# The first feed-forward tiles moved into the last attention step, with a shorter transpose of the score maxima

## The diff under test

Six things are changed.

- The maxima of a step (128 partitions x 16) go through one transpose to 16 rows of 128 instead of four to 4 rows of 512, and ScalarE copies 16 x 128 instead of 4 x 512.
- Tiles 0 and 1 of each feed-forward part are computed in units 5 and 7 of the last attention step, tile 0 in bank 4 and tile 1 in bank 5.
- In the feed-forward ticks ScalarE takes the gelu before the tick's other items, and TensorE's `back` stands before the tick's items.
- The gate's exponential moves from ScalarE to GpSimd, as a power of e.
- In the opening, the exponential's two partition halves share bank 6, and each round has one addition on VectorE and one copy on ScalarE over 128 partitions instead of two over 64.
- There, the splitting of the first layer's weights moves from GpSimd to VectorE, in thirds, and the wait for the scaled row stands before the sign operation.

```diff
@@ hidden tiles
+def hidden_bank(s):
+    return 5 if s == 1 else 4
...
-                if what == "m" and u == 0 and s < tiles:
+                if what == "m" and u == 0 and EARLY <= s < tiles:
                     hidden(l, s)
...
+                    if s == STEPS - 1 and u in (5, 7):
+                        hidden(l, (u - 5) // 2)
+                if what == "m" and u == 1 and s >= 2:
+                    back(l, s - 2)
                 for key in todo[tick]:
                     work(*key)
-                if what == "m" and u == 1 and s >= 2:
-                    back(l, s - 2)
@@ hidden: waits
-                if n > 0:
-                    pe.wait_ge(f_free, n)
+                if n > 0 and s != 1:
+                    pe.wait_ge(f_free, n - 1 if s == EARLY else n)
@@ ScalarE
+                if what == "m" and u == 0 and s < EXPERTS[l] * B * FT:
+                    gelu_tile(l, s)
                 for key in todo[tick]:
                     work(*key)
-                if what == "m" and u == 0 and s < EXPERTS[l] * B * FT:
-                    gelu_tile(l, s)
@@ gate: ScalarE, then GpSimd
-                    act.activation(tmp4[:, 1, :, :], tmp4[:, 0, :, :], ACT.Exp).then_inc(cw_exp, 1)
+                    pool.tensor_tensor(tmp4[:, 1, :, :], euler[:, :, :], tmp4[:, 0, :, :], ALU.pow).then_inc(cw_exp, 1)
@@ maxima
-                    for t in range(TT):
-                        ins = pe.transpose(bank[0:4, 128 * t:128 * t + 128], negmax[:, (STEPS * l + i) % 2, t, :], ident[:, :])
+                    ins = pe.transpose(bank[0:16, 0:128], negmax[:, (STEPS * l + i) % 2, :, :].rearrange("p h t -> p (h t)"), ident[:, :])
...
-                    act.activation(mrow[:, m % 2, :], bank[0:4], ACT.Copy).then_inc(misc_free, 1)
+                    act.activation(mrow[:, m % 2, :], bank[0:16, 0:128], ACT.Copy).then_inc(misc_free, 1)
@@ opening: exponential
-                for z in range(2):
-                    h = half(z)
-                    dve.wait_ge(exp_ev, 2 * r + z + 1)
-                    dve.tensor_tensor(EM[h, r % 2].rearrange("p x b j -> p (x b) j"), EX[h, r % 2].rearrange("p x b j -> p (x b) j"),
-                                      one[h, :].unsqueeze(1).broadcast_to([D, 4, D]), ALU.add).then_inc(exp_add, 1)
+                dve.wait_ge(exp_ev, r + 1)
+                dve.tensor_tensor(EM[:, r % 2].rearrange("p x b j -> p (x b) j"), EX[:, r % 2].rearrange("p x b j -> p (x b) j"),
+                                  one[:, :].unsqueeze(1).broadcast_to([128, 4, D]), ALU.add).then_inc(exp_add, 1)
@@ opening: weights, now on VectorE, three thirds for each of three pieces
+            def low_third(n, k):
+                hi, lo, rows, low, src = weights(n)
+                dve.wait_ge(raw_hi, n + 1)
+                high, at = (hi if low.start == 0 else hi[64:low.stop]), slice(C * k, C * k + C)
+                ins = dve.tensor_tensor(lo[:, at], src[low][:, at], high[:, at].bitcast(F32), ALU.subtract)
+                if k == 2:
+                    ins.then_inc(raw_lo, 1)
```

More of the change, by code:

```diff
@@ L1 @@
 from contextlib import ExitStack
+import math
 import numpy as np
@@ L36 @@
 ROUNDS = DEGREE - 1 + SQUARINGS
+EARLY = 2
 EBASE = [sum(EXPERTS[:l]) for l in range(LAYERS + 1)]
@@ L281 @@
     "PE": dict(ym=0, l0=0, ln1=0, ln2=0, qk=0, tok=0, v=0, max=0, proj=0, gate=0, warm=0),
-    "ACT": dict(ym=0, scale=0, root=1, ln1=0, ln2=0, qk=0, tok=0, max=0, split=0, bias=0, wg=0, gexp=0),
+    "ACT": dict(ym=0, scale=0, root=1, ln1=0, ln2=0, qk=0, tok=0, max=0, split=0, bias=0, wg=0),
     "DVE": dict(add=0, inverse=0, stats1=0, stats2=0, mean1=0, mean2=0, v=0, proj=0, out=0, turn=0, warm=0, var=0, root=0, centre=0, fin=0,
                 gate=0, weigh=0),
-    "POOL": dict(mean1=1, mean2=1, ln1=1, ln2=1, qk=1, out=1, proj=1, tok=1, root=3, split=1, centre=1, fin=1, wg=1,
+    "POOL": dict(gexp=0, mean1=1, mean2=1, ln1=1, ln2=1, qk=1, out=1, proj=1, tok=1, root=3, split=1, centre=1, fin=1, wg=1,
                  ones=0, vones=0),
@@ L360, in hm @@
             return ((HQ, HMv, HQ, HMq) if EXPERTS[l] == 1 else (HQ, HMv, HQ0, HMw))[b]
-        mrow = W1[0][96:100, 4, 0:2 * N].rearrange("p (z n) -> p z n", z=2)
+        mrow = W1[0][96:112, 4, 0:256].rearrange("p (z n) -> p z n", z=2)
         here = [o_rest]
@@ L382, in build @@
         neghalf = rest("neghalf", [128, H])
+        euler = rest("euler", [128, TT, 4])
         xn = rest("xn", [128, TT, C + 64])
@@ L396, in build @@
         qkcol = rest("qkcol", [126, QT, 2])
-        negmax = rest("negmax", [128, 2, TT, 4])
+        negmax = rest("negmax", [128, 2, 4, TT])
         rsum = rest("rsum", [128, 16])
@@ L750, in place_max @@
                     row = HALF * (i // 2) + QROW
-                    sp.dma_start(QK[row:row + 1, s % 4, 0, i % 2, :].bitcast(F32),
-                                 mrow[i:i + 1, m % 2, :].bitcast(F32)).then_inc(mrow_in[m % 2], 16)
+                    sp.dma_start(QK[row:row + 1, s % 4, 0, i % 2, :].bitcast(F32).rearrange("o (t n) -> o t n", t=TT),
+                                 mrow[TT * i:TT * i + TT, m % 2, :].bitcast(F32)).then_inc(mrow_in[m % 2], 16)
             def load_rows(kind, l, b):
@@ L872, in _ @@
                 root_pair(j)
-                for slot, kind, *args in BACKGROUND:
-                    if kind == "split" and slot == j:
-                        low_weights(*args)
             pool.tensor_tensor(rootd[D:128, :], roots[D:128, LEAD:LEAD + D, 0], unit4[D:128, :], ALU.mult).then_inc(diag_ready, 1)
@@ L959, in work @@
                     low_weights(i)
+                elif kind == "gexp":
+                    pool.wait_ge(logits, i + 1)
+                    pool.tensor_tensor(tmp4[:, 1, :, :], euler[:, :, :], tmp4[:, 0, :, :], ALU.pow).then_inc(cw_exp, 1)
+                    pool.wait_ge(cw_exp, i + 1)
                 elif kind == "wg":
+                    pool.memset(euler[:, :, :], math.e).then_inc(pool_done, 1)
+                    pool.wait_ge(pool_done, pool_step())
                     pool.wait_ge(wg_hi, 3)
@@ L1026, in column @@
                     step()
+                if 0 <= t < D - 1:
+                    dve.wait_ge(g_scaled, t + 1)
                 dve.wait_ge(spread_done, j + 1)
@@ L1032, in column @@
                     return
-                if t >= 0:
-                    dve.wait_ge(g_scaled, t + 1)
                 dve.wait_ge(dve_done, signed)
@@ L1068, in skew_turn @@
                 dve.wait_ge(up_ready, 1)
-                for z in range(2):
-                    dve.scalar_tensor_tensor(out=Up[half(z)].rearrange("p b j -> p (b j)"), in0=ps[half(z), 6 + z, 0:2 * D], scalar=-1.0,
-                                             in1=Up[half(z)].rearrange("p b j -> p (b j)"), op0=ALU.mult, op1=ALU.add).then_inc(skew_sum, 1)
+                dve.scalar_tensor_tensor(out=Up[:, :, :].rearrange("p b j -> p (b j)"), in0=ps[:, 6, 0:2 * D], scalar=-1.0,
+                                         in1=Up[:, :, :].rearrange("p b j -> p (b j)"), op0=ALU.mult, op1=ALU.add).then_inc(skew_sum, 1)
             for j in range(D + LEAD):
@@ L1083, in _ @@
                         add_unit(args[0] + 1)
+                    if kind == "split" and slot == j:
+                        low_third(*args)
             dve.wait_ge(diag_ready, 1)
@@ L1111, in negmax_unit @@
                 h = 2 * half + pair
-                dve.tensor_reduce(negmax[:, m % 2, t, h:h + 1], ps[:, row_bank(l, s, i), :],
+                dve.tensor_reduce(negmax[:, m % 2, h, t:t + 1], ps[:, row_bank(l, s, i), :],
                                   AX, ALU.max, negate=True).then_inc(a_free, 1)
@@ L1355, in skew_spread @@
             def skew_spread():
-                act.wait_ge(skew_sum, 2)
+                act.wait_ge(skew_sum, 1)
                 sc = 2.0 ** -SQUARINGS
[L1359 to L1362, removed]
+                for i, x in enumerate((sc, -sc)):
+                    ins = act.activation(EX[:, 0, i], Up[:, :, :], ACT.Copy, scale=x / DEGREE)
+                ins.then_inc(exp_ev, 1)
                 for i, x in enumerate((sc, -sc)):
@@ L1371, in exp_copy @@
                 k = 1.0 / (DEGREE - 1 - r) if r < DEGREE - 1 else 1.0
[L1372 to L1375, removed]
+                act.wait_ge(exp_mm, 2 * r + 2)
+                act.activation(EX[:, (r + 1) % 2].rearrange("p x b j -> p (x b j)"), ps[:, 6, 0:4 * D], ACT.Copy, scale=k).then_inc(exp_ev, 1)
             def row_copy(l):
@@ L1479, in work @@
                     return
-                if kind == "gexp":
-                    act.wait_ge(logits, i + 1)
-                    act.activation(tmp4[:, 1, :, :], tmp4[:, 0, :, :], ACT.Exp).then_inc(cw_exp, 1)
-                    return
                 bank = ps[:, 7, :]
@@ L1541, in gelu_tile @@
                     act.wait_ge(g_lo, n - 1)
-                act.activation(g32[:, n % 2, :], ps[:, 4, :], ACT.Gelu if l == 1 else ACT.Gelu_apprx_tanh,
```

(19 more changed lines are left out.)

## The program it belongs to

```python
def _L0_cond_ref(x, cond, P, W, b):           # rotation
    U, _ = jnp.linalg.qr(P)                   # P is 288 x 64
    R = expm(skew(silu(cond) @ W.T + b))      # 64 x 64 for each sequence
    z = x @ U
    return x + (z @ R - z) @ U.T

def layer(x, c):                              # L1, L2 (layer-normed q, k), L3
    sh_a, sc_a, g_a, sh_m, sc_m, g_m = split(silu(c) @ W_ada + b_ada, 6)
    h = layernorm(x) * (1 + sc_a) + sh_a
    q, k, v = heads(h @ W_qkv + b_qkv)        # 16 heads of 18
    x = x + g_a * (softmax(q @ k.T / sqrt(18)) @ v @ W_proj + b_proj)
    h = layernorm(x) * (1 + sc_m) + sh_m
    return x + g_m * (gelu(h @ W1 + b1) @ W2 + b2)   # 288 -> 1152 -> 288

# L3: sum over 4 experts e of cw[e] * (gelu(h @ W1[e] + b1[e]) @ W2[e] + b2[e]),
# cw = softmax over the top 2 of h @ w_gate, 0 for the others
```

## Baseline

| | us |
|---|---|
| median of three runs | 1967.41 (1962.33 to 1976.23) |
| profiled execution | 1970.8, span 1969.0 |
| TensorE matmuls busy | 1757.8 (89%) |
| VectorE busy | 1187.5 (60%) |
| ScalarE busy | 946.6 (48%) |
| GpSimd busy | 564.5 (29%) |

### Profiler output for the unedited kernel

How to read it: one execution, slowest core, us unless ns; L and a number is a source line. 1 busy time by engine, 2 the same in 40 slices (tenths; PEclk the granted TensorE clock), 3 DMA queues, 4 the chain that set the end, 5 groups by cost and what they waited for, 6 DMA issues and landing times.

```text
span 1969.0 us, 28260 instructions
## 1 busy us (share of the span) xinstructions
PE 1757.8 (89%) x9982; PEld 1142.4 (58%) x9982; DVE 1187.5 (60%) x2584; ACT 946.6 (48%) x1668; POOL 564.5 (29%) x565
## 2 busy tenths in 40 slices
PE   5665899998997889898899889999898899999998
PEld 2333444433786644443368664443367798888897
DVE  7882777773554667667436557777435555555554
ACT  2332476657354457766745247576743322222221
POOL 4432222214454233332435222221522201101000
PEclk9998799998998979999899999998989999999999
DMA  7101333331001223323100223333101000100000
GB/s 244 68 2 41 105 105 90 93 111 46 10 1 40 85 63 87 98 63 113 55 11 1 85 54 102 101 97 109 37 6 50 19 25 19 43 10 28 1 25 25
DMA packets 70476, 116.53 MB, mean 59 GB/s; under 512 B 14819, under 2 KB 29843, under 8 KB 70047
## 3 DMA queue, kind: packets, MB, share of 16 engines
q1 hardware_dynamic: 70336, 114.72, 19.4%
HBM read 83.46 MB, written 30.73 MB: 58 GB/s over the span
## 4 chain that ended last, share of the span: by engine, by line
PE 67%; DVE 11%; ACT 10%; issue 5%; DMA 4%; SPq 2%; POOL 2%; DVEq 0%; ACTq 0%; POOLq 0%
PE ps L1682 24%; PE ps L1766 14%; PE ps L1735 7%; PE ps L1721 7%; PE ps L1831 6%; PE ps L1703 4%; ACT Pr L1531 3%; DMA heads_t<-stage 2%; PE ps L1806 2%; ACT xn L1423 1%; DVE X L1130 1%; DVE negmax L1112 1%; ACT HQ L1506 1%; PE ps L1572 1%; PE ps L1826 1%
## 5 line engine op out<-in xcount | busy, mean ns | idle before, releaser
L1112 DVE TENSOR_REDUCE negmax<-ps 128x1 f32<-128x512 f32 x768 | 489.2, 681 | 232.9 <-PE ps L1703 228.3
L1531 ACT ACTIVATE Pr<-ps 128x512 f32<-128x512 f32 x768 | 410.7, 602 | 201.2 <-PE ps L1721 200.1
L1542 ACT ACTIVATE g<-ps,b1col 128x512 f32<-128x512 f32 x216 | 148.6, 688 | 453.1 <-PE ps L1682 432.3
L1301 DVE CAST G<-g 128x512 fp32r<-128x512 f32 x216 | 121.5, 562 | 313.7 <-ACT g L1542 312.8
L1721 PE MATMUL ps<-QK 55*128 55x512 f32 x768 | 239.6, 519 | 38.2 <-ACT Pr L1531 29.1
L1766 PE MATMUL ps<-W2a,G 128*128 128x288 f32 x1728 | 264.1, 303 | 7.2 <-DVE G L1303 5.8
L1766 PEld LDWEIGHTS ps<-W2a,G 128*128 128x128 f32 x1728 | 246.6, 193 | 20.6 <-DVE G L1303 10.5
L1735 PE MATMUL ps<-Pr,V 128*32 128x512 f32 x1536 | 223.2, 655 | 0.0
L1721 PEld LDWEIGHTS ps<-QK 55*128 55x128 f32 x768 | 92.0, 193 | 209.7 <-ACT Pr L1531 112.7
L1703 PE MATMUL ps<-QK 54*128 54x512 f32 x768 | 194.3, 437 | 20.5 <-DVE negmax L1112 11.7
L1303 DVE TENSOR_TENSOR G<-g,G 128x512 fp32r<-128x512 f32 x216 | 167.0, 773 | 7.4
(11 more groups left out here) (220 smaller groups left out, 2305.2 us busy)
## 6 DMA issues: line engine op xcount, KB each, us to landing
QK<-heads_t SPq DMA_DIRECT2D x192, 144.0 KB
heads_t<-stage SPq DMA_DIRECT2D x96, 252.0 KB
QK<-heads_t SPq DMA_DIRECT2D x192, 72.0 KB
raw<-in_w SPq DMA_DIRECT2D x18, 432.0 KB
raw<-in_w SPq DMA_DIRECT2D x12, 576.0 KB
WA<-in_ada_w SPq DMA_DIRECT2D x3, 1728.0 KB
heads_t<-stage SPq DMA_DIRECT2D x24, 144.0 KB
QK<-W1a SPq DMA_DIRECT2D x192, 2.0 KB, 2.7
```

The costliest lines, as they stand in the source:

```text
L1112: dve.tensor_reduce(negmax[:, m % 2, t, h:h + 1], ps[:, row_bank(l, s, i), :], AX, ALU.max, negate=True).then_inc(a_free, 1)
L1301: dve.tensor_copy(G[:, n % 3, 0, :], g32[:, n % 2, :]).then_inc(g_hi, 1)
L1531: act.activation(Pr[:, t % 2, 2 * half + pair, :], ps[:, (16 * s + u) % 3, :], ACT.Exp, scale=SCALE).then_inc(b_free, 1)
L1542: act.activation(g32[:, n % 2, :], ps[:, 4, :], ACT.Gelu if l == 1 else ACT.Gelu_apprx_tanh, bias=b1col[:, e, s % FT:s % FT + 1]).then_inc ...
```

## Expected

TensorE was taken to bound attention and feed-forward, a column-by-column chain through VectorE and a small TensorE product the opening. Terms 18 + 8 + 7 + 5 = 38 us, from 1967.4 to 1929 us, range 1908 to 1948.

## Measured

Run time went down by 3.6%.

The change takes 1898.6 us (median of four runs, 1896.5 to 1902.9) against 1971.0 us in the same rounds: 72.4 us less, ratio 0.964 with a 95% interval of 0.9597 to 0.9683. The prediction was 1929 us with a range of 1908 to 1948, so the gain is nearly twice the forecast of 38 us.

What follows compares the result with a forecast made beforehand.

Steps and rivals of the forecast that it cites:

- The order of the items: Feed-forward parts: gelu ahead of ScalarE's other work, counted with the gate's exponential on GpSimd, gives 7 us.
- the one row on TensorE's wait for the gelu's bank: Feed-forward parts, profile before: TensorE waits 18.4 us for the gelu's bank, in 18 pieces.
- The early tiles: First two feed-forward tiles in the last attention step, in two banks: about 2.5 us for each of three parts, 8 us.
- the forecast's own counter-case: Waits only move to the exponentials, extra products delay the last step's by 3 us a layer, opening loses 3 us: 1973 us.
- The gate's exponential: On GpSimd, without its 1.28 us table load and the load back, four times; part of 7 us with the gelu's place.
- The transposes: Attention: three of four transposes of the score maxima go, 144 in all; 18 us counted as gain.
- The count of 22.8 us: Attention: 144 transposes of score maxima taken away, at 0.158 us each, before any discount.
- The discount for new waits on the exponentials: Attention: some of the 22.8 us only turns into waiting for ScalarE's exponentials, 29.1 us before; 18 us counted.
- The opening: Column chain: one addition saves about 0.4 us in each of 19 rounds, 7.6 us; with splitting and roots 5 us net.
- the splitting on VectorE: Opening: nine pieces of weight splitting, now on VectorE, take some 3 us back.
- GpSimd's roots were held up: Opening: GpSimd's roots are no longer held up by the weight splitting; within the 5 us net, no size of its own.

## Afterwards

### Why the prediction was wrong

The direction was right and the size was not: 72 us came where 38 were forecast. The main cause of the gain is the order of the work inside the feed-forward ticks. With only the two reorderings made to the kernel before (ScalarE's gelu ahead of its other items, TensorE's second products ahead of its items), it ran 29 us faster (ratio 0.985, 0.9816 to 0.9885), the largest single part of the 72, and TensorE's idle time in the three feed-forward parts fell from 70.2 to 40.6 us, where the whole change has 38.7.

- **The order of the items was mis-sized; this is the step that failed.** The forecast gave 7 us to the gelu's new place and the gate's exponential together, from the one row on TensorE's wait for the gelu's bank, and nothing, without a reason, to the second products standing ahead of the items. Both halves of the reordering count. With the gelu put back behind ScalarE's items the kernel took 1911.6 us, 7 us more by the ratios and 13 by the medians, and TensorE's wait for it rose from 6.1 to 21.0 us. With the second products put back behind the items it took 1920.2 us, 14 us more by the ratios and 22 by the medians, and the waits for bank 7 rose from 1.8 to 14.6 us. The forecast read one wait and did not ask who waits for the other shared bank: items that follow each other there wait for its emptying, 1.6 us each behind a norm's transposes, and 1.8 us of other products between them hide it.
- **The early tiles were wrong.** The forecast had 8 us from computing two tiles in the last attention step, since that step has no query scores. With them undone the kernel took 1895.7 us, against 1898.6 with them (ratios 0.9603 and 0.964, with intervals that overlap), and TensorE's wait for the gelu was 6.1 us either way. TensorE is busy there for 9.7 of 11.0 us without them, so they push the last exponentials back, as the forecast's own counter-case had it: over the three layers the last exponential comes 6.7 us later with them, and the way from there to the tenth gelu is 6.1 us shorter. What is won at the head of the feed-forward part is lost before it.
- **The gate's exponential was wrong.** It was to give part of 7 us through table loads saved. With the exponential back on ScalarE the kernel took 1898.2 us, no longer than with it on GpSimd. The loads cost 1.28 us each in every row. The Trainium skill, "ScalarE: Activation LUTs", section "What ACT_TABLE_LOAD costs", has about 1283 ns for the load, with which this trace agrees. But once the gelu goes first, the loads fall into ScalarE's spare time: it is busy for 149 us of the 518 of the last feed-forward part with the loads, for 138 without.
- **The transposes came out near the forecast, in part by luck.** The forecast was 18 us; with four transposes put back the kernel took 1918.3 us, 20 us more by the medians and 14 by the ratios. The count of 22.8 us behind it was too high, as it priced a long transpose like one of four that overlap: alone it takes 0.291 us, four take 0.637, so 16.6 us of busy time went. The discount for new waits on the exponentials did not show either: TensorE's wait for them fell from 29.1 to 25.2 us. ScalarE's copy became shorter as well (0.58 to 0.26 us); how much that adds wasn't tried by itself.
- **The opening was mis-sized, and one of its signs was wrong.** Forecast were 5 us: about 0.4 us saved in each of 19 rounds of the matrix exponential, and 3 us lost by splitting weights on VectorE. The first exponential of the attention came 16.3 us earlier, and the chain over the columns took 123.6 us in place of 140.2. With the splitting back on GpSimd that chain took 127.7 us. So 12.5 us went with it there, most of them in the rounds, whose columns shrank from 2.47 to 1.85 us. The sign operation moved from 0.98 to 0.42 us behind the addition's start, which is more than the 0.43 us addition taken out; the operation behind it follows after 0.19 us where it was 0.25, as the change also moved a wait there. The two were not run apart. And the splitting on VectorE, priced at 3 us lost, was a gain of 4.1 us of the chain. Not because GpSimd's roots were held up, as forecast: beside each of the three 2.0 us pieces on GpSimd, a product of the chain on VectorE took 1.77 us instead of 0.16. On VectorE the 0.46 us thirds fit where it waits for TensorE.

The parts come to about 29 us from the order, 14 to 20 from the transposes and 12 to 17 from the opening, 55 to 66 in all, beside nothing measurable from the early tiles and the gate. The opening's lower bound is there because the first exponential varied between 208.6 and 213.3 us in kernels with the same opening (224.9 before). The rest up to 72 us lies within the intervals of these numbers.

### What to carry to other kernels

Where one bank or buffer serves a queue of small items, put an independent product as long as the emptying between two of them, and put the operation that frees the busiest bank first in its engine's queue: here the time was in the order, though no operation was removed. Before work is moved into a stage because one kind of work has ended there, read that stage's own window: with the bounding engine busy for about 9 tenths of it, the move gave nothing here. On a chain of short operations, compare each one's duration with and without background work running on another engine: the delay can show as a longer operation and not as a wait.

### What the runs showed of the hardware

- VectorE's additions of 64 x 256 took 0.87 us for two and one of 128 x 256 took 0.43 us: doubling the partitions cost nothing. The Trainium skill, "VectorE: DVE Perf Modes", section "Why `tensor_reduce` can't reduce along partition axis", says that data streams along the free dimension with each partition lane a pipeline of its own, and this trace agrees.
- GpSimd's power over 128 x 16 elements took 3.07 us as a median of four, against 0.22 us for ScalarE's exponential between two table loads of 1.28 us: about as long as what it replaced, but on another engine.

```profile
L969 POOL TENSOR_TENSOR tmp<-euler,tmp x4: 2955/3072/3340, 1385.6 to 1508.1; 128x16 f32<-128x16 f32 x4
```

- An operation on VectorE grew while GpSimd worked. With the weights split on GpSimd, a product of 128 x 1 elements on VectorE took 1.77 us in place of 0.16 each of the three times that a 2.00 us piece ran on GpSimd, and ended within 0.02 us of the piece; a reciprocal of 0.15 us inside the same piece was not longer than elsewhere. The profile shows this as busy time of VectorE and not as a wait.
- The same stretch of work ran at different granted clocks in one execution. In the kernel with the early tiles undone, the last step of the first attention, up to the first gelu, had a mean of 1.00, all at 2.4 GHz, and took 13.6 us (11.9 busy); that of the second had 0.71, partly at the lower level of 1.2 GHz, and took 17.5 us (15.9 busy). TensorE had been busy for 23.7 of the 26.3 us before the first and for 29.2 of the 32.9 us before the second.

```profile
456.30:469.90 13.60, 11.90 (x60) 4.32 (x57) 3.10 (x7) 11.57 (x21) 5.62 (x4) 1.00 0.10 33
932.90:950.40 17.50, 15.86 (x57) 5.72 (x57) 3.10 (x7) 11.60 (x22) 5.62 (x4) 0.71 0.08 26
```

- Single stages of single profiles so differ by several us: the second attention took 304.7, 297.2 and 295.2 us in three kernels that agree there but for the early tiles. Its idle time differed less (31.3, 29.9 and 28.2 us), so idle times and waits are the safer things to compare.
